# Chunk programs of VectorE, ScalarE, GpSimd and SyncE written out in full instead of looped

### What is the reference?

```python
# x: 8 sequences x 1024 tokens x 128; 8 heads of 128; 8 experts of width 512; all float32
sa, ca, ga, sb, cb, gb = split(silu(c) @ wmod)       # per sequence; |ga|, |gb| at least 0.25
h = layernorm(x) * (1 + ca) + sa
q, k = l2norm(h @ Wq), l2norm(h @ Wk)                # per head
v, alpha = h @ Wv, sigmoid(h @ Wg)
# for every token t:  S = alpha_t * S + k_t v_t^T ;  o_t = S^T q_t
x = x + ga * (o @ Wo)
h = layernorm(x) * (1 + cb) + sb
e = argmax(h @ gate_w + gate_b)                      # one expert per token
x = x + gb * (relu(h @ W1[e] + b1[e]) @ W2[e] + b2[e])
```

### What was edited?

`slots` loses its loop: every engine's program now has all slots one after the other, with Python integers as chunk numbers. `need` then emits waits against constants (and none where the count is not positive), addresses are constants, and `bank_m_free` and `live_chunk`, which already treat integers apart from registers, are as before. The loops of the expert layer stay.

```diff
-LOOP = (4, 62)
...
-        def slots(engine, slot, written_out=False):
-
-            if written_out:
-                for i in range(FIRST, LAST + 1):
-                    slot(i, i % 2)
-                return
-            for i in range(FIRST, LOOP[0]):
-                slot(i, i % 2)
-            with engine.Fori(LOOP[0] // 2, LOOP[1] // 2) as n:
-                for par in range(2):
-                    slot(n * 2 + par, par)
-            for i in range(LOOP[1], LAST + 1):
+        def slots(engine, slot):
+
+            for i in range(FIRST, LAST + 1):
                 slot(i, i % 2)
...
-            slots(pe, slot, written_out=True)
+            slots(pe, slot)
```

### What did one profiled run look like?

How to read it: one execution, slowest core, us unless ns; L and a number is a source line. 1 busy time by engine, 2 the same in 40 slices (tenths; PEclk the granted TensorE clock), 3 DMA queues, 4 the chain that set the end, 5 groups by cost and what they waited for, 6 DMA issues and landing times. The chain is left out here.

```text
span 1700.3 us, 86421 instructions
## 1 busy us (share of the span) xinstructions
PE 1558.2 (92%) x34416; PEld 1376.1 (81%) x34417; DVE 1264.6 (74%) x3733; ACT 1064.2 (63%) x2859; POOL 779.3 (46%) x672
## 2 busy tenths in 40 slices
PE   2699999999999999999999999999999999768886
PEld 2588888888888888888888888888888888657775
DVE  2478888888878888888888888888888888634443
ACT  0266666666666666666666666666666666446665
POOL 2134444444444444444444444444444444357776
PEclk9699999999999999999999999999999999879999
DMA  6000000000000000000000000000000000023332
GB/s 215 5 13 19 19 19 19 19 17 19 19 14 19 17 19 19 19 19 19 19 19 19 19 18 18 19 19 19 19 14 19 19 18 17 14 74 102 98 100 79
DMA packets 50607, 53.61 MB, mean 32 GB/s; under 512 B 10716, under 2 KB 44006, under 8 KB 49808
## 3 DMA queue, kind: packets, MB, share of 16 engines
q1 hardware_dynamic: 41136, 30.01, 5.6%
q0 software_dynamic: 9184, 19.03, 3.9%
HBM read 31.70 MB, written 17.83 MB: 29 GB/s over the span
## 5 line engine op out<-in xcount | busy, mean ns | idle before, releaser
L1044 DVE TENSOR_TENSOR qk<-qk,t_prod 128x1024 f32<-128x1024 f32 x384 | 471.9, 1229 | 106.7 <-PE bank_l L527 80.5
L896 POOL DMA_INDIRECT slots_table<-chunk_rows,slot_no x64 | 86.4, 1350 | 474.5 <-DVE slot_no L1160 474.5
L860 POOL TENSOR_TENSOR rstd<-var_eps,minus_half 128x1 f32<-128x1 f32 x128 | 128.0, 1012 | 177.1 <-DVE var_eps L988 177.1
L527 PEld LDWEIGHTS bank_l<-qk 128*32 128x32 f32 x16384 | 167.1, 110 | 48.7 <-issue 24.4
L527 PE MATMUL bank_l<-qk 128*32 128x32 f32 x16384 | 194.5, 189 | 12.0 <-DVE qk L1044 7.5
L881 POOL TENSOR_TENSOR o_pairs<-o_sb 128x512 f32<-128x512 f32 x64 | 118.9, 1857 | 169.1 <-ACT o_sb L711 169.1
L711 ACT ACTIVATE o_sb<-bank_h,rq_norm 128x128 f32<-128x128 f32 x256 | 73.2, 369 | 162.3 <-PE bank_h L561 162.3
L441 PE MATMUL bank_q<-h_t,wq_sb 128*128 128x128 f32 x1024 | 143.8, 284 | 0.8 <-ACT h_t L711 0.5
L711 ACT ACTIVATE o_sb<-bank_y,rq_norm 128x128 f32<-128x128 f32 x256 | 73.2, 369 | 105.0 <-PE bank_y L561 105.0
L441 PE MATMUL bank_a<-h_t,wg_sb 128*128 128x128 f32 x1024 | 137.0, 277 | 0.0
L441 PE MATMUL bank_k<-h_t,wk_sb 128*128 128x128 f32 x1024 | 136.8, 277 | 0.0
(11 more groups left out here) (201 smaller groups left out, 3926.3 us busy)
## 6 DMA issues: line engine op xcount, KB each, us to landing
rows<-h_x SPq DMA_DIRECT2D x64, 128.0 KB, 1.8
x_next<-x SPq DMA_DIRECT2D x64, 64.0 KB, 2.1
x_res<-x SPq DMA_DIRECT2D x64, 64.0 KB, 1.8
rows<-mod_rows SPq DMA_DIRECT2D x64, 64.0 KB, 1.6
w_sb<-w SPq DMA_DIRECT2D x2, 1032.0 KB, 9.3
w_sb<-w SPq DMA_DIRECT2D x2, 1024.0 KB, 11.5
slots_table<-chunk_rows,slot_no POOLq DMA_INDIRECT x64, 3.9
alpha<-rows,token_rows POOLq DMA_INDIRECT x39, 3.0
```

The lines of the kernel that those rows point to most:

```text
L527: last = mm(to[at, h * n:(h + 1) * n], k[:, at], moving, start=True, stop=True)
L860: return nc.gpsimd.tensor_tensor(out_, in_, minus_half[:, 0:in_.shape[1]], ALU.pow)
L896: hold(nc.gpsimd.indirect_dma_start(slots_table[:, :].rearrange("r (p one) -> (r p) one", one=1), offset(slot_no[:, 0:1]), chunk_rows[:, 0:1],
L1044: v.tensor_tensor(both_of, both_of, side_products(par, m), ALU.mult).then_inc(queries_ready[l], 1)
```

### What were the times without the change?

| | |
|---|---|
| median of three runs | 1702.4 us (1698.68 to 1702.46) |
| profiled execution, its own time | 1702.8 us |
| its span | 1700.3 us |
| TensorE matmuls busy | 1558.2 us (92%) |
| VectorE busy | 1264.6 us (74%) |
| ScalarE busy | 1064.2 us (63%) |
| GpSimd busy | 779.3 us (46%) |
| instructions fetched (queue q8) | 271 packets, 4.44 MB |

### What did the forecast say?

The prediction took TensorE to set the pace in the middle of the program. From 1702.4 us it took 10 us of waiting for the second norm and added 1 us for instruction fetch: about 1693 us, range 1680 to 1705 us.

### What happened to the run time?

Change in run time: -0.63%.

The kernel takes 1692.57 us after the change (median of 11 runs, 1687.41 to 1695.8), against 1702.46 us before in 11 runs beside it: ratio 0.9937, 95% interval 0.9926 to 0.9949, so about 10.7 us less (8.7 to 12.6). The profiled execution's span is 1690.8 us.

A forecast was written before the change was run, and what follows sets the result against it.

The forecast's parts named there:

- VectorE's register instructions lay on the chain to the second layer norm: Second layer norm: gaps between dependent instructions on VectorE reach TensorE, whose transpose waited 14.4 us in 38 cases.
- TensorE's idle time in the looped chunks: 58 looped chunks, some 1,260 us: TensorE sets the pace; its idle time, 25 to 36 us, is the most to win.
- the wait for the norm would go altogether: TensorE's transpose after the second norm: 10.0 us of waiting over 37 chunks, 0.27 us each, is taken away.
- The step that sized the saving on the chain: VectorE's chain to the second norm: shorter gaps at the add after the gate and the scale save 0.3 us per chunk.
- The 1 us added for instructions that are fetched in a stream: Four engines now fetch instructions in a stream; TensorE's such pauses reach 1.5 us, so about 1 us is added.
- The strongest way to a slower kernel that the prediction named: Pauses of 1.5 us on VectorE reach TensorE in a third of 58 chunks: about 1721 us; chance of slower 0.16.
- the branch after every second chunk: Loops of VectorE, ScalarE, GpSimd and the DMA-issuing engine: this branch goes, with register updates and waits against a register.
- ScalarE and GpSimd would bring little: ScalarE's and GpSimd's programs: both have slack, so their shorter gaps bring little.
- the theory: Follow-up experiments' theory A: the length of the chain from y_sb to the second norm alone paid; whole gain, ratio about 0.994.

### Why was the prediction right in time, and where a term was off?

The predicted 1693 us, within 1680 to 1705, met 1692.6 us. It forecast about 9 us less, and the ratio gives 10.7 us less (8.7 to 12.6), so the agreement to 1 us is closer than the measurement can tell.

The main cause of the measured gain is the one that the prediction named: VectorE's register instructions lay on the chain to the second layer norm, whose result TensorE's transpose waits for. With all programs written out this wait fell from 14.4 to 4.9 us over the span, 9.5 us of the 9.9 us between the medians. With VectorE alone written out the ratio to the kernel before was 0.9942; with ScalarE, GpSimd and SyncE alone written out it was 0.9988, with an interval that holds 1. With everything written out and 0.41 us of GpSimd work put on the same chain the ratio went back to 0.9994, the wait having returned.

That TensorE's idle time in the looped chunks, estimated at 25 to 36 us, is the most that could be won, held: in one 400 us stretch it fell from 11.4 to 7.6 us, not to nothing. That the wait for the norm would go altogether, worth 10.0 us, held nearly: 9.5 us went, and in the stretch 150 to 1390 us 9.2 us became 0.2 us. Where else TensorE's time could have come from shows in its idle time of all lengths over the same 52 chunks: 31.8 us before and 23.1 us after, of which 8.3 and 0.3 us lie ahead of this transpose. Ahead of its level matmuls, which wait for other work of VectorE, it went only from 6.9 to 6.0 us, although there too one gap on VectorE shrank by 108 ns a chunk.

The step that sized the saving on the chain missed. The prediction put it at 0.3 us per chunk, from the gap ahead of the residual and the one ahead of the scale. It measured 0.43 us: the prediction left out 108 ns ahead of the gating multiply, where an address is made up from a register, and 33 ns at the norm's last step. The miss did not show in the time because the need was smaller: a chunk in which nothing else intervenes went from 21.64 to 21.44 us, 0.2 us. After the change TensorE goes from its level-5 matmuls straight to the transpose, which starts 0.34 us behind the norm's end in the median instead of 0.15, and that 0.2 us is slack. Other lengths of the chain agree: with the norm 8.30 us behind the last output matmul the chunk takes 21.44 to 21.47 us, with 8.49 us (VectorE's loop with eight slots a turn) 21.48 us, and with 8.65 to 8.79 us 21.61 to 21.65.

The 1 us added for instructions that are fetched in a stream was not seen. The four engines fetched 0.65 MB instead of 0.13 MB on their queue, and in the stretch 150 to 1390 us VectorE's pauses without a releaser are two, 0.4 and 0.3 us; TensorE's ahead of its update matmuls did not grow (2.5 to 2.1 us). The strongest way to a slower kernel that the prediction named, pauses of 1.5 us on VectorE in a third of the chunks and 1721 us, did not come about in straight code. Such pauses did appear, larger, where a loop was kept and its body made long: with eight slots a turn VectorE stood still for some 4.6 us at each jump back (27.6 us in six), and the kernel took 1.0101 of the time before.

The prediction also counted the branch after every second chunk among what goes. Nothing of the gain is seen to come from it: VectorE's operations around a jump start 0.19 us apart before the change, as without a jump. That ScalarE and GpSimd would bring little fits the 0.9988 of the kernel with ScalarE, GpSimd and SyncE written out, whose interval allows at most about 6 us and also none.

One thing stays open: whether a shorter chain alone, with all register work left in place, brings the same gain. Two edits were to show it and did not shorten the chain enough. With 104 of 512 columns left out of GpSimd's first sum of heads the norm came 8.65 us behind the last output matmul, against 8.74 before, and the kernel took 1.0129 of the time; with half of that sum made earlier and part of VectorE's state work moved behind the residual it came at 8.79 us, and the ratio was 1.0010. So this side of the theory was not shown. That lengthening the chain takes the gain away was.

### What carries over to other kernels?

On an engine that another waits for, look at where the instructions that make up wait values and addresses stand: they cost their time on a chain of dependent small operations (here 0.03 to 0.18 us ahead of an operation) and little where the engine has something else in flight. Here VectorE lost 21 register instructions a chunk, and ahead of only six of its 53 operations a chunk did the median gap shrink by more than 0.02 us. Before writing programs out, find the one wait of the busiest engine that such a chain ends in, and take its total, with gaps too short for the list (under 0.15 us), as an estimate of the gain. Judge an edit of a chain by when its result arrives, not by whether the wait vanishes from the list: with GpSimd's sum begun earlier, the wait for the norm fell from 14.4 to 4.2 us on the list with the time unchanged.

### What did the runs show of the hardware?

A loop's jump back cost nothing visible with a short body and 4.6 us with a long one. With two slots a turn VectorE's trace has 190 instructions between one jump and the next, and the pair of operations around the jump starts 0.19 us apart, as without a jump. With eight slots there are 649, and one jump back cost 2.37 and then 2.20 us of standstill, 4.6 us in the mean of six, while the way out of the loop cost nothing. Behind each of these six jumps the queue that fetches for these engines shows three packets, the first 1.0 to 1.3 us after the jump; with two slots a turn it shows none in the middle of the program. That queue carried 0.57 MB with that loop, 0.39 MB with VectorE written out altogether and 0.13 MB with loops of two slots. The Trainium skill, page "Runtime: NRT & Kernel Launch", section "Instruction fetch mechanics", states that most engines hold 512 instructions in two pages and that a taken branch to a target outside them waits for a fetch; the trace agrees on both sides of that figure, with 190 and with 649 instructions a turn.

Straight code did not cost what the jumps did: with 63 packets more on that queue VectorE shows two pauses without a releaser in the middle of the program, 0.7 us together.
